# Ranking routed tokens: one table of high and low parts, two matmuls a pick and two VectorE operations a ranking

## What was changed

The low parts of the turned table, which had a table of their own (`ownT[1]`), now lie in rows 32 to 39 of the same table as the high parts in rows 0 to 7; the one-hots are written twice, to match. A pick is then one matmul for each half of the columns. The third operation of a ranking (equal weights of earlier tokens in the own tile) is folded into the second: it subtracts the token's own weight and compares with `least`, which is -2e-38 where the other token is earlier and 0 elsewhere. The tables are blanked with memset instead of by a subtraction of two copies of the identity, and there are five memsets. `zT`, `own2`, `hot` and `least` get homes in buffers that exist already.

```diff
@@ -41,6 +41,7 @@
 CAP = -(-TOK * 2 * 5 // (E * 4))
 ROW = D + 4
 GW = 2 * N - P
+TINY = 2.0e-38
 
 
 def wait_at(eng, sem, base, per, const, least=0):
@@ -1283,28 +1284,32 @@
         pR = [m.psum(f"pR{i}", [P, TOK]) for i in range(2)]
         pY = [m.psum(f"pY{i}", [P, 512]) for i in range(2)]
         sh1, sh2 = g.sh1, g.sh2
-        zT = g.sh1_raw[0:E, 0, :]
 
         h_raw = m.sb("h_raw", [P, 4, TOKH])
         h = (g.oT[0][:, :, 0:TOKH], g.oT[0][:, :, TOKH:TOK])
         iota_i, iota_f = m.sb("iota_i", [P, E], mybir.dt.int32), m.sb("iota_f", [P, E])
-        earlier = m.sb("earlier", [P, P])
+        least = g.sh1_raw[:, 0, :]
         sig, top8 = m.sb("sig", [P, TT, E]), m.sb("top8", [P, TT, 8])
         pr = m.sb("pr", [P, TT, E])
         col = {n: m.sb(n, [P, TT]) for n in ("smax", "rmax", "psum_", "rsum", "two", "rtwo")}
         idx8 = m.sb("idx8", [P, TT, 8], U32)
         eidx, w2 = m.sb("eidx", [P, TT, 2]), m.sb("w2", [P, TT, 2])
-        hot, hotw = m.sb("hot", [P, TT, 2, E]), m.sb("hotw", [P, TT, 2, E])
-        any_, own, own2 = m.sb("any", [P, TT, E]), m.sb("own", [P, TT, E]), m.sb("own2", [P, TT, E])
-
-        ownT = (g.spare[:, 0, :], g.spare[:, 1, :])
+        hotw = m.sb("hotw", [P, TT, 2, E])
+        any_, own = m.sb("any", [P, TT, E]), m.sb("own", [P, TT, E])
+
+        TWIN = 32
+        SEEN = TWIN + E
+        hot = g.sh1_raw[:, 1, :].rearrange("p (t k c) -> p t k c", k=2, c=2 * TWIN)
+        ownT = g.spare[:, 0, :]
         hotT = g.spare[:, 2:4, :]
 
-        counts = m.sb("counts", [P, TT, 2, 4])
+        counts = m.sb("counts", [P, TT, 2, 3])
         place = m.sb("place", [P, TT, 2])
         id_i, dummy_i = m.sb("id_i", [P, TT], mybir.dt.int32), m.sb("dummy_i", [P, -(-CAP // P)], mybir.dt.int32)
         dummy = m.sb("dummy", [P, -(-CAP // P)])
-        junk = [m.sb(f"junk{i}", [P, TOK + P]) for i in range(2)]
+        junk = [m.sb(f"junk{i}", [P, TOK]) for i in range(2)]
+        zT = junk[1][0:E, :]
+        own2 = junk[0][:, 0:TT * 2 * TWIN].rearrange("p (t c) -> p t c", c=2 * TWIN)
         names = ("iota_ok", "tri_ok", "gated", "zT_ok", "z_turned", "blank_ok", "chain", "neg_ok", "own_ok", "own_turned", "hot_turned", "ownTh_ok",
                  "ownTl_ok", "hotT_ok", "picked", "ranked", "counts_ok", "id_ok", "dummy_ok", "pay_ok",
                  "h_done", "gelu_ok", "hh_ok", "hl_ok", "hl2_ok", "y_done", "y_ok", "placed", "place_ok", "xb_ok")
@@ -1417,10 +1422,11 @@
                 pool.iota(iota_i[:, :], pattern=[[1, E]], base=0, channel_multiplier=0).then_inc(s["iota_ok"], 1)
                 pool.iota(id_i[:, :], pattern=[[P, TT]], base=1, channel_multiplier=1).then_inc(s["id_ok"], 1)
                 pool.iota(dummy_i[:, :], pattern=[[P, RT]], base=TOK + 1, channel_multiplier=1).then_inc(s["dummy_ok"], 1)
-                pool.memset(earlier[:, :], 1.0).then_inc(s["tri_ok"], 1)
-                pool.wait_ge(s["tri_ok"], 1)
-
-                pool.affine_select(out=earlier[:, :], in_=earlier[:, :], compare_op=ALU.is_gt, fill=0.0, base=0,
+                pool.memset(least[:, P:TOK], 0.0).then_inc(s["tri_ok"], 1)
+                pool.memset(least[:, 0:P], -TINY).then_inc(s["tri_ok"], 1)
+                pool.wait_ge(s["tri_ok"], 2)
+
+                pool.affine_select(out=least[:, 0:P], in_=least[:, 0:P], compare_op=ALU.is_gt, fill=0.0, base=0,
                                    pattern=[[-1, P]], channel_multiplier=1).then_inc(s["tri_ok"], 1)
 
                 pool.wait_ge(g.shb2_in, 16)
@@ -1505,9 +1511,7 @@
                         pe.wait_ge(s["ranked"], u - 1)
                     for n in range(2):
                         cols = slice(n * 512, (n + 1) * 512)
-                        one = hotT[:, k, t * P:(t + 1) * P]
-                        pe.matmul(pR[u % 2][:, cols], one, ownT[0][:, cols], start=True, stop=False)
-                        mm = pe.matmul(pR[u % 2][:, cols], one, ownT[1][:, cols], start=False, stop=True)
+                        mm = pe.matmul(pR[u % 2][:, cols], hotT[:, k, t * P:(t + 1) * P], ownT[:, cols], start=True, stop=True)
                     mm.then_inc(s["picked"], 1)
 
 
@@ -1525,11 +1529,11 @@
                     hidden(0, mt)
                 pe.wait_ge(s["own_ok"], 1)
                 for t in range(TT):
-                    mm = pe.transpose(pR[0][0:E, t * P:(t + 1) * P], own2[:, t, :], g.ident[:, :])
+                    mm = pe.transpose(pR[0][0:SEEN, t * P:(t + 1) * P], own2[:, t, 0:SEEN], g.ident[:, :])
                 mm.then_inc(s["own_turned"], 1)
                 for k in range(2):
                     for t in range(TT):
-                        mm = pe.transpose(pR[1][0:E, t * P:(t + 1) * P], hot[:, t, k, :], g.ident[:, :])
+                        mm = pe.transpose(pR[1][0:SEEN, t * P:(t + 1) * P], hot[:, t, k, 0:SEEN], g.ident[:, :])
                     mm.then_inc(s["hot_turned"], 1)
                     if k == 0:
                         hidden(0, 5)
@@ -1626,11 +1630,11 @@
                 for u in range(4):
                     gelu(u)
                 act.wait_ge(s["own_turned"], 1)
-                act.wait_ge(s["blank_ok"], 4)
-                act.activation(ownT[0][0:E, :], pR[0][0:E, :], ACT.Copy).then_inc(s["ownTh_ok"], 1)
+                act.wait_ge(s["blank_ok"], 5)
+                act.activation(ownT[0:SEEN, :], pR[0][0:SEEN, :], ACT.Copy).then_inc(s["ownTh_ok"], 1)
                 for k in range(2):
                     act.wait_ge(s["hot_turned"], k + 1)
-                    act.activation(hotT[0:E, k, :], pR[1][0:E, :], ACT.Copy).then_inc(s["hotT_ok"], 1)
+                    act.activation(hotT[0:SEEN, k, :], pR[1][0:SEEN, :], ACT.Copy).then_inc(s["hotT_ok"], 1)
 
                 def high_of_w1(i, e):
                     at(act, w1_in[e % 2], i, 16, 16 * (e // 2 + 1))
@@ -1696,13 +1700,18 @@
 
                 def wide(a, n):
                     return a.unsqueeze(2).broadcast_to([P, TT, n])
+
+                def twin(a):
+                    return a.rearrange("p t (d c) -> p t d c", c=TWIN)[:, :, :, 0:E]
+
+                def both(a):
+                    return a.unsqueeze(2).broadcast_to([P, TT, 2, E])
                 dve.wait_ge(s["iota_ok"], 1)
                 link(dve.tensor_copy(iota_f[:, :], iota_i[:, :]))
 
-                some = g.ident[:, :].unsqueeze(1).broadcast_to([P, TT, P])
-                for table in (ownT[0][:, :], ownT[1][:, :], hotT[:, 0, :], hotT[:, 1, :]):
-                    dve.tensor_tensor(table.rearrange("p (t c) -> p t c", c=P), some, some,
-                                      ALU.subtract).then_inc(s["blank_ok"], 1)
+                for table in (g.sh1_raw[:, 1, :], junk[0][:, 0:TT * 2 * TWIN], ownT.bitcast(F32),
+                              hotT[:, 0, :].bitcast(F32), hotT[:, 1, :].bitcast(F32)):
+                    dve.memset(table, 0.0).then_inc(s["blank_ok"], 1)
                 dve.wait_ge(s["neg_ok"], 1)
 
                 link(dve.tensor_scalar(sig[:, :, :], sig[:, :, :], 1.0, None, ALU.add))
@@ -1732,22 +1741,24 @@
                 dve.tensor_copy(g.n3[:, :, D], id_i[:, :]).then_inc(s["pay_ok"], 1)
                 dve.tensor_copy(g.n3[:, :, D + 1], eidx[:, :, 0]).then_inc(s["pay_ok"], 1)
                 dve.tensor_copy(g.n3[:, :, D + 2:D + 4], w2[:, :, :]).then_inc(s["pay_ok"], 1)
+                dve.wait_ge(s["blank_ok"], 5)
                 for k in range(2):
-                    ins = dve.tensor_tensor(hot[:, :, k, :], iota_f[:, :].unsqueeze(1).broadcast_to([P, TT, E]),
-                                            wide(eidx[:, :, k], E), ALU.is_equal)
+                    ins = dve.tensor_tensor(twin(hot[:, :, k, :]), both(iota_f[:, :].unsqueeze(1).broadcast_to([P, TT, E])),
+                                            eidx[:, :, k].unsqueeze(2).unsqueeze(3).broadcast_to([P, TT, 2, E]), ALU.is_equal)
                 link(ins)
                 for k in range(2):
-                    ins = dve.tensor_tensor(hotw[:, :, k, :], hot[:, :, k, :], wide(w2[:, :, k], E), ALU.mult)
+                    ins = dve.tensor_tensor(hotw[:, :, k, :], hot[:, :, k, 0:E], wide(w2[:, :, k], E), ALU.mult)
                 link(ins)
-                link(dve.tensor_tensor(any_[:, :, :], hot[:, :, 0, :], hot[:, :, 1, :], ALU.add))
+                link(dve.tensor_tensor(any_[:, :, :], hot[:, :, 0, 0:E], hot[:, :, 1, 0:E], ALU.add))
                 link(dve.tensor_tensor(own[:, :, :], hotw[:, :, 0, :], hotw[:, :, 1, :], ALU.add))
 
-                dve.scalar_tensor_tensor(out=own2[:, :, :], in0=any_[:, :, :], scalar=-1.0, in1=own[:, :, :],
-                                         op0=ALU.add, op1=ALU.add).then_inc(s["own_ok"], 1)
+                link(dve.tensor_scalar(any_[:, :, :], any_[:, :, :], -1.0, None, ALU.add))
+                dve.tensor_tensor(twin(own2[:, :, :]), both(any_[:, :, :]), both(own[:, :, :]),
+                                  ALU.add).then_inc(s["own_ok"], 1)
                 dve.wait_ge(s["ownTh_ok"], 1)
```

(14 more changed lines are left out.)

## The computation

```python
s = sigmoid(xf @ proj_w.T + proj_b) + expert_bias
probs = softmax(log(clip(s, 1e-12)), axis=-1)
topk_w, topk_idx = top_k(probs, 2)
topk_w = topk_w / clip(topk_w.sum(-1, keepdims=True), 1e-12)
pair_e, pair_w, pair_tok = topk_idx.reshape(-1), topk_w.reshape(-1), repeat(arange(N), 2)
wmat = where(pair_e[None, :] == arange(E)[:, None], pair_w[None, :], -inf)
kept_w, kept_pair = top_k(wmat, cap)                 # per expert
xe = xf[pair_tok[kept_pair]]
h = gelu(einsum('ecd,ehd->ech', xe, fc1_w) + fc1_b)
oe = einsum('ech,edh->ecd', h, fc2_w) + fc2_b
y = zeros((N, C)).at[kept_tok].add(oe * kept_w)
sh = gelu(xf @ sh1_w.T + sh1_b) @ sh2_w.T + sh2_b    # shared expert
return x + sh + y
```

## The kernel as it stood

| What | Before |
|---|---|
| median of 3 runs | 644.66 us |
| the profiled execution's own time | 645.76 us |
| its span | 644.0 us |
| TensorE busy (share of the span) | 601.5 us (93%) |
| VectorE busy | 369.5 us (57%) |
| stretch 490 to 497 us: busy TensorE / VectorE, granted clock | 0.59 / 6.12 us, 0.80 |
| stretch 497 to 504 us | 6.01 / 1.31 us, 0.71 |
| stretch 504 to 530 us | 25.89 / 21.78 us, 1.00 |
| stretch 530 to 545 us | 15.00 / 13.06 us, 1.00 |
| last ranking ends / `hidden` ends / first turn of an expert's rows starts | 539.2 / 544.4 / 550.1 us |

### Its profile

The page is one execution under the profiler, slowest core; times in us unless marked ns, Lnnn a source line. Parts: engine busy times, 40 slices in busy tenths (PEclk is TensorE's granted clock), DMA queues, the critical chain, the costliest instruction groups (busy, mean ns, idle before and its releaser), DMA issues. The chain is left out here.

```text
span 644.0 us, 11036 instructions
## 1 busy us (share of the span) xinstructions
PE 601.5 (93%) x3866; PEld 500.0 (78%) x3866; DVE 369.5 (57%) x1117; ACT 380.5 (59%) x756; POOL 311.7 (48%) x216
## 2 busy tenths in 40 slices
PE   7999999999999999989999999999645999999984
PEld 6889999998999899866666666678523798898974
DVE  3455554563565457317676776763448687276871
ACT  4667666664777464328888888863334507366640
POOL 4878657966696564100000110100673474258994
PEclk9999999999999999999999999999858999999996
DMA  7947774676542500010111111602031032358623
GB/s 259 396 160 195 202 183 145 169 186 174 166 152 91 164 0 18 17 55 25 39 58 59 58 58 51 226 2 92 41 119 78 0 108 91 128 140 210 172 34 41
DMA packets 35316, 73.45 MB, mean 114 GB/s; under 512 B 4128, under 2 KB 13728, under 8 KB 34752
## 3 DMA queue, kind: packets, MB, share of 16 engines
q1 hardware_dynamic: 31552, 68.03, 34.1%
q0 software_dynamic: 3712, 4.75, 4.3%
HBM read 58.73 MB, written 14.03 MB: 113 GB/s over the span
## 5 line engine op out<-in xcount | busy, mean ns | idle before, releaser
L632 POOL TENSOR_TENSOR front_cNl<-front_rawN,front_cNh 128x1024 fp32r<-128x1024 f32 x32 | 76.5, 2394 | 33.3 <-ACT front_cNh L477 33.3
L624 POOL TENSOR_TENSOR front_cTl<-front_rawT,front_cTh 128x1024 fp32r<-128x1024 f32 x31 | 73.9, 2390 | 32.0 <-ACT front_cTh L468 32.0
L1078 ACT ACTIVATE all_lent<-all_lent,heads_negmax 128x256 f32<-128x256 f32 x128 | 63.5, 498 | 24.5 <-DVE heads_negmax L1213 24.5
L81 PE MATMUL front_pO<-front_cNh,front_pth 128*128 128x256 f32 x256 | 77.4, 302 | 0.0
L493 ACT ACTIVATE front_pth<-front_ring 128x512 fp32r<-128x512 f32 x64 | 38.1, 596 | 63.5 <-PE front_ring L285 63.1
L1213 DVE CUSTOM_DVE_ANT_0 all_lent<-heads_pS,heads_bias 128x256 f32<-128x256 f32 x128 | 46.6, 420 | 49.7 <-PE heads_pS L984 49.7
L83 PE MATMUL front_pO<-front_cNh,front_ptl 128*128 128x256 f32 x256 | 72.4, 283 | 0.0
L82 PE MATMUL front_pO<-front_cNl,front_pth 128*128 128x256 f32 x256 | 72.3, 282 | 0.0
L729 DVE TENSOR_TENSOR front_ptl<-front_ring,front_pth 128x512 fp32r<-128x512 f32 x64 | 43.9, 686 | 38.1 <-ACT front_pth L493 38.1
L1469 POOL DMA_INDIRECT out<-ffn_junk,exp_index x24 | 44.5, 1855 | 29.6 <-DVE ffn_junk L1845 24.3
L81 PE MATMUL front_pS<-front_cTh,front_qh 128*128 128x512 f32 x126 | 50.6, 402 | 1.5 <-DVE front_cTl L829 1.5
(11 more groups left out here) (274 smaller groups left out, 1706.4 us busy)
## 6 DMA issues: line engine op xcount, KB each, us to landing
front_rawT<-ctxT SPq DMA_DIRECT2D x32, 512.0 KB, 6.0
front_rawN<-ctxN SPq DMA_DIRECT2D x32, 512.0 KB, 4.3
bias_table<-front_table SPq DMA_DIRECT2D x8, 512.0 KB, 6.8
all_room<-fc SPq DMA_DIRECT2D x8, 512.0 KB, 4.0
all_small<-fc SPq DMA_DIRECT2D x8, 512.0 KB, 3.8
heads_bias<-bias_table SPq DMA_DIRECT2D x8, 384.0 KB, 3.4
places<-heads_zeros SPq DMA_DIRECT2D x8, 325.0 KB, 6.0
all_room<-places SPq DMA_DIRECT2D x8, 260.0 KB, 3.3
```

The lines of the kernel that those rows point to most:

```text
L81: pe.matmul(out, lhs[0], rhs[0], start=start, stop=False)
L624: pool.tensor_tensor(lo, rawT[:, h % RING, :, :], hi.bitcast(F32), ALU.subtract).then_inc(s["cTl_ok"] if st else first_l[half], 1)
L632: pool.tensor_tensor(lo, rawN[:, h % RING, :, :], hi.bitcast(F32), ALU.subtract).then_inc(s["cNl_ok"], 1)
L1078: act.activation(prob[u % 2][:, a, :], prob[u % 2][:, a, :], ACT.Exp, bias=negmax[:, u % 2, a:a + 1], scale=-1.0, accum_out=sums[:, u % 2, ...
```

## A guess before measuring

TensorE was taken to bound the picks, with VectorE just keeping up. 7.4 us for matmuls, less 1.0 us for new waits, plus 1.6 us from setup make 8.0 us: 636.7 us, range 633.5 to 641.5 us.

## Timing with the edit

The kernel now needs 1.5% less time.

The changed kernel takes 635.09 us (median of 4 runs, 634.56 to 635.5) against 644.68 us before (4 runs, 642.93 to 647.95). The ratio is 0.985, with a 95% interval from 0.9808 to 0.9892: faster by 1.5%, some 9.6 us, and by between 7 and 12 us.

What follows compares the result with a forecast made beforehand.

Steps and rivals of the forecast that it cites:

- TensorE sets the pace: Between 504 and 545 us TensorE is busy 40.89 of 41 us; 32 fewer pick matmuls of 0.23 us save 7.4 us.
- new waits: 1 us taken off the gain, as VectorE's low parts of the hidden values follow the last ranking.
- VectorE keeps up: During the picks, 16 shorter rankings give back 4.3 us, leaving VectorE about 30.5 us of work for TensorE's 33.6 us.
- The wide folded operation costs like the plain one: In the rankings, the wider operation that stays costs like the present one; at 128 columns both take 346 ns.
- the strongest way to end slower: Wide ranking operations read SBUF at the blanking's slow rate, adding some 10.6 us to VectorE: 647 us; slower by over 1%: 0.05.
- The setup ahead of the picks: Before the picks TensorE waits 6.41 us for VectorE's table; cheaper memsets free up to 2.5 us, 1.6 us counted as gained.
- doubled one-hots and one more operation: Added work on VectorE ahead of the picks, costing some 0.8 us of what the memsets free.

## Afterwards

### Why the prediction was right, and by how much its terms were off

A pick is TensorE's product that lays out for 128 tokens the weights of all 1024; a ranking is VectorE's count over it; folding means that two of the three operations of a ranking became one. The main cause of the measured 1.5% is that 32 of the picks' 64 matmuls of 512 columns left a queue of TensorE that nothing else held up. Between the first pick and the first turn of an expert's rows the time fell from 45.80 to 38.97 us; with each of the remaining matmuls done twice it was 45.79 us again, and the kernel took 642.01 us. Each matmul has a weight load of its own, of 188 ns beside the matmuls; it went and came back with its matmul, and no run tells the two apart.

**TensorE sets the pace there.** The prediction took 7.4 us for 32 matmuls of 0.23 us, from a stretch in which TensorE was busy 40.89 of 41 us, and took off 1.0 us for new waits, 6.4 us in all. The stretch gained 6.83 us. This held, and two tests bear it out: removing VectorE's third operation, with four matmuls a pick kept, left the stretch at 45.79 us and the kernel at 643.9 us (before: 643.62 us on the same chip), and doing the remaining matmuls twice took away the whole 6.8 us. The Trainium skill, "TensorE: Matmul & The Clock Gate", section "Step-by-step: what each phase is for", says that a matmul's throughput is set by the columns that stream in, one a cycle. By that rule the low parts ride along free on further rows of the same matmul. The trace agrees: the median record of a pick matmul is 394 ns with both parts in the table, and was 390 ns with one.

**VectorE keeps up, nearly.** The prediction gave it 30.5 us of work for 33.6 us of TensorE and 1.0 us of new waits. VectorE had no wait for a pick after the first, three picks waited 1.0 us for a ranking, and 0.6 us of the 7.4 us did not arrive. The folding is needed for a small part of the gain only: with two matmuls a pick and the three operations put back the stretch took 40.55 us, so folding is worth 1.6 us there, while with four matmuls a pick it was worth nothing. In the whole kernel even the 1.6 us are not resolved: 635.81 us with three operations, 635.09 us with two, and the intervals overlap. The work of an engine that is not the limit turned into time only once the other had been made shorter.

**The wide folded operation costs like the plain one.** The prediction set it by the 346 ns of both forms at 128 columns, and named a slow read of SBUF beside GpSimd, at 2.28 us for 1024 columns, as the strongest way to end slower, at 647 us. The folded operation took 1.28 us for 1024 columns, as the comparison had, and did so while GpSimd worked. The group of the changed kernel, 476 to 550 us (busy us, mean ns, idle before):

```profile
L1772 DVE SCALAR_TENSOR_TENSOR ffn_junk<-ffn_pR,ffn_w,all_room 128x1024 f32<-128x1024 f32 x2 | 2.5, 1282 | 3.1 <-PE ffn_pR L1514 3.1
```

The figure on which the prediction set this way to fail was misread: 2.28 us is the mean of four subtractions, of which three took 1.2 to 1.3 us and one 5.61 us, while GpSimd's addition of 5.55 us ran. Its price did not come out of its own figures either: 16 operations of 576 columns at 1.00 us more for 1024 are 9.0 us, not 10.6 us. Neither is a term of the sum.

What held up the blanking was something that the folded operation doesn't share: the blanking read two operands in SBUF, the folded one reads one there and one in PSUM. The Trainium skill, "SBUF — State Buffer", section "Who interferes with whom", has this rule: a VectorE instruction with two SBUF inputs contends with a GpSimd instruction that reads SBUF, and one with at most one such input outside the two-port modes doesn't. The trace agrees on both sides: beside additions of GpSimd a subtraction of 1024 columns took 5.61 us instead of 1.2 us, and the folded operation 1.28 us, as the comparison did.

**The setup ahead of the picks.** For the stretch from the start of the ffn stage to the turning of the weights' table, in which VectorE prepares that table, the prediction counted 1.6 us: up to 2.5 us from the blanking, less 0.8 us for doubled one-hots and one more operation. The trace has 1.9 us, and the kernel before with nothing changed but the memsets gained 2.0 us in the median (interval 0.1 to 3.3 us). The sign and the way are shown: VectorE's chain no longer starts behind the blanking but waits for ScalarE, 1.85 us. Split at the chain's first link, the stretch was 9.43 + 10.43 us before and 7.15 + 10.81 us after: the start came 2.3 us earlier. The added work is best read from two kernels with memsets in both: 10.33 us of links with the old one-hots, 10.81 us with the doubled ones and the one operation more, so 0.5 us and not 0.8. The stretch also moves by itself: with the old blanking it was 19.86 and 19.24 us in two kernels, with memsets 17.96 to 18.50 us in four, in step with ScalarE's exponential, done 7.1 to 7.7 us after the stage's start.

**The sum.** 7.4 - 1.0 + 1.6 = 8.0 us was forecast, 636.7 us; 635.09 us were measured, inside the range. The two stretches where the change acts gained 6.83 + 1.90 = 8.7 us. The mechanisms held, and the sizes were 0.4 us (6.4 for 6.83) and 0.3 us (1.6 for 1.9) too low. That is 0.7 us of the 1.6 us by which the forecast was off. The rest up to the 9.6 us of the medians is not put down to the change. 0.5 us between turning and first pick is also gone (6.69 us against 7.32 us) in the kernel where only the ranking was folded; it goes with the granted clock of TensorE, which in the first 4 us of that piece was 0.50 in the kernel before, 0.64 there and 0.60 after the change. And the kernel before spreads over 4 to 5 us from run to run.

### What to carry to other kernels

Where a product is made of several passes over the high and low parts of one operand with the same other operand, and its contraction uses few rows (8 here), put the parts on further rows and do one pass: here the matmul took as long with both parts as with one. Before shortening the work of the second engine in such a pair, see which of the two waits: here some 4.3 us less on VectorE were worth nothing until TensorE had lost its 7 us, and then 1.6 us of the stretch. A blanking by subtraction of two SBUF operands is no cheap operation beside a working GpSimd (9.12 us for four tables); a memset is (four of 0.91 us). And look at the single operations behind a mean before you take it for a rate: 2.28 us was three times 1.2 us and one wait.

### What the runs showed of the hardware

VectorE and GpSimd held each other up, by whole operations. One of VectorE's subtractions took 5.61 us instead of 1.2 us while GpSimd's addition into x ran. GpSimd gained from the memsets too: beside the subtractions its affine select took 1.19 us and its addition 5.55 us; beside the memsets 0.29 and 4.56 us. The addition started at 478.67 us and the second subtraction ended at 479.77 us: the 1.0 us that the addition lost is about that overlap of 1.1 us.

Tiny operations of VectorE can last as long as a large one of GpSimd. Timeline of the changed kernel, 486 to 491 us, in which GpSimd makes low parts in operations of 1.3 us each:

```profile
485.20 5.11 POOL L1438 TENSOR_TENSOR at_oTh<-ffn_h_raw,at_oTh 128x512 fp32r<-128x512 f32 x4 [3.66 <-ACT at_oTh L1626]
...
487.82 1.21 DVE L1736 TENSOR_TENSOR ffn_two<-ffn_top 128x8 f32<-128x8 f32 x1
...
489.06 1.28 DVE L1737 TENSOR_SCALAR ffn_two<-ffn_two 128x8 f32<-128x8 f32 x1
490.38 0.20 DVE L1738 RECIPROCAL ffn_rtwo<-ffn_two 128x8 f32<-128x8 f32 x1
```

Both operations ended 0.03 us after an operation of GpSimd did (at 489.03 and 490.34 us, GpSimd's at 489.00 and 490.31 us). In the kernel before the same two operations, with GpSimd idle, took 0.17 us each:

```profile
493.93 0.17 DVE L1727 TENSOR_TENSOR ffn_two<-ffn_top 128x8 f32<-128x8 f32 x1
494.13 0.17 DVE L1728 TENSOR_SCALAR ffn_two<-ffn_two 128x8 f32<-128x8 f32 x1
```

There it was other links of the chain that ran beside GpSimd: an addition over 64 elements at 0.82 us and a clamp at 1.18 us. So the earlier start didn't escape the collisions, it only shifted them to other links: beyond the added 0.5 us the links took as long after as before. In the kernel with the ranking folded alone, whose chain started 9.40 us into the stage, that addition took some 0.2 us and the links 9.84 us in all, against 9.43 us and 10.43 us before: 0.6 us by where the collisions fell, with the same operations in the chain.
